# Quantised attention fed by pairs of row tiles in place of groups of four, with its queues' orders written anew

**Profiler page.** The page is one execution under the profiler, slowest core; times in us unless marked ns, Lnnn a source line. Parts: engine busy times, 40 slices in busy tenths (PEclk is TensorE's granted clock), DMA queues, the critical chain, the costliest instruction groups (busy, mean ns, idle before and its releaser), DMA issues.

```text
span 2340.5 us, 35011 instructions
## 1 busy us (share of the span) xinstructions
PE 2000.3 (85%) x12078; PEld 1370.6 (59%) x12078; DVE 1477.7 (63%) x4628; ACT 1093.6 (47%) x2672; POOL 736.1 (31%) x740
## 2 busy tenths in 40 slices
PE   4888888998999999788799998578787899998679
PEld 3555556776565554555557786467454466666546
DVE  6666536555565567777635874887677665666663
ACT  2333343545433332667512666677574225667232
POOL 3222133110222232225452653553433231111353
PEclk9999998999999999988899999789798899999899
DMA  6999702000100002101162456000320000000100
GB/s 241 329 329 333 239 1 86 19 19 1 59 1 1 1 1 88 47 19 52 43 261 66 143 154 210 1 1 13 112 83 32 1 1 17 1 1 1 39 1 37
DMA packets 40302, 180.38 MB, mean 77 GB/s; under 512 B 6816, under 2 KB 24352, under 8 KB 36992
## 3 DMA queue, kind: packets, MB, share of 16 engines
q1 hardware_dynamic: 32496, 157.04, 19.8%
q0 software_dynamic: 7632, 21.11, 2.6%
HBM read 154.93 MB, written 98.89 MB: 108 GB/s over the span
## 4 chain that ended last, share of the span: by engine, by line
PE 63%; DVE 17%; ACT 12%; POOL 4%; issue 3%; DMA 0%; DVEq 0%; POOLq 0%; SPq 0%; ACTq 0%
PE ps L216 40%; PE ps L739 5%; ACT BIG L816 4%; PE ps L711 3%; PE ps L758 3%; PE ps L1983 3%; PE ps L281 2%; ACT BIG L291 2%; PE ps L1995 1%; PE ps L845 1%; DVE BIG L291 1%; DVE XN L272 1%; PE ps L1355 1%; PE ps L3412 1%; DVE BIG L779 1%
## 5 line engine op out<-in xcount | busy, mean ns | idle before, releaser
L216 PE MATMUL ps<-BIG 128*128 128x256 f16 (+2 forms) x1616 | 339.9, 360 | 26.3 <-DVE BIG L2584 12.9
L816 ACT ACTIVATE BIG<-BIG,SML 128x256 f32<-128x256 f32 (+1 forms) x768 | 302.6, 482 | 20.7 <-DVE SML L779 20.6
L216 PEld LDWEIGHTS ps<-BIG 128*128 128x128 f16 (+1 forms) x1616 | 223.5, 140 | 120.1 <-issue 64.4
L291 ACT ACTIVATE BIG<-ps 128x512 f32<-128x512 f32 (+1 forms) x304 | 162.6, 570 | 219.8 <-PE ps L739 180.3
L739 PE MATMUL ps<-CST,BIG 128*128 128x128 f32 x1408 | 221.1, 293 | 49.2 <-ACT BIG L816 31.8
L739 PEld LDWEIGHTS ps<-CST,BIG 128*128 128x128 f32 x1408 | 163.3, 148 | 127.5 <-ACT BIG L816 79.9
L636 POOL TENSOR_TENSOR BIG<-BIG 128x512 f16<-128x512 f32 x120 | 142.3, 1187 | 276.7 <-ACT BIG L570 248.4
L216 PE MATMUL ps<-XN,BIG 128*128 128x512 f16 x864 | 203.8, 391 | 14.2 <-ACT BIG L547 5.3
L779 DVE CUSTOM_DVE_ANT_0 BIG<-ps,BIG 128x256 f32<-128x256 f32 x512 | 181.2, 419 | 27.4 <-PE ps L711 27.2
L220 POOL TENSOR_SCALAR SML<-SML 128x4 f32<-128x4 f32 (+1 forms) x88 | 25.2, 286 | 530.2 <-DVE SML L260 252.7
L291 DVE COPY BIG<-ps 128x512 f32<-128x512 f32 (+1 forms) x176 | 110.2, 638 | 95.0 <-PE ps L739 85.7
(11 more groups left out here) (402 smaller groups left out, 3832.0 us busy)
## 6 DMA issues: line engine op xcount, KB each, us to landing
slots<-in_zeros SPq DMA_DIRECT2D x28, 2640.0 KB, 68.3
WA<-slots SPq DMA_DIRECT2D x95, 132.0 KB, 2.2
BIG<-in_l1e SPq DMA_DIRECT2D x2, 4224.0 KB, 20.3
BIG<-spread SPq DMA_DIRECT2D x16, 512.0 KB, 5.7
BIG<-in_l0e SPq DMA_DIRECT2D x8, 768.0 KB, 8.0
BIG<-in_ctxT SPq DMA_DIRECT2D x8, 512.0 KB, 7.4
BIG<-in_ctxT SPq DMA_DIRECT2D x16, 256.0 KB, 3.0
BIG<-in_ctx SPq DMA_DIRECT2D x16, 256.0 KB, 3.4
```

What stands on the lines that cost most here:

```text
L216: m = T.e.matmul(ps, l, r, start=i == 0, stop=i == len(pairs) - 1)
L291: return q.e.activation(o, i, ACT.Copy) if q is A else q.e.tensor_copy(o, i)
L816: A.e.activation(s[:, q, 0:kn[q]], s[:, q, 0:kn[q]], ACT.Exp, bias=mx[:, q:q + 1], scale=-1.0).then_inc(*(A.sig("exp", p, n, i) if q else ...
```

**Old kernel.**

| what | value |
|---|---|
| median of 3 runs | 2339.57 us (2331.21 to 2342.12) |
| the profiled execution's own time | 2342.37 us |
| its span, first to last instruction | 2340.5 us |
| mean granted TensorE clock, of full speed | 0.937 |
| busy over the span: TensorE, VectorE, ScalarE, GpSimd | 2000.3, 1477.7, 1093.6, 736.1 us |
| end of the first sum of the combination | 1444.4 us after the span's start |
| first product of sublayer 7 | 1655.5 us after the span's start |

**Computes.**

```
x = x + L1_ffn(layernorm(x))          # 32 experts, the top 4 of each row, weighted and summed
x = x + L2_attn(layernorm(x))

def quant_dequant(x, maxval, type):    # blocks of 128 values
    s = max(abs(block)) / maxval
    return (block / s).astype(type) * s

def L2_attn(x):
    xd = qd_e4m3(x)                                          # first quantisation, "x1"
    xn = (xd - mean(xd)) / sqrt(var(xd) + 1e-5) * ln_w + ln_b
    q, k, v = qd_e4m3(xn) @ qd_e4m3(W).T                     # second quantisation, "x2"
    q, k = rope(q), rope(k)
    p = softmax(qd_e5m2(q) @ qd_e5m2(k).T / 16)
    return qd_e4m3(p @ v) @ qd_e4m3(Wo).T
```

**Patch.**

- The four groups of four tiles become eight pairs of two tiles (`pair_pe`, `pair_dve`, `pair_act`, `pair_pool`), each with its own part of the combination. The instructions of VectorE and GpSimd that took 128x1024 values take 128x512 and come twice as often; those on small columns come twice as often at half the width. ScalarE's instructions stay the same in number and shape, except for the copy of the transposed rows.
- A pair is transposed into one bank, and one engine copies it: ScalarE the even pairs, VectorE the odd ones (`xt6_copy`). A batch waits for its own pair (`("qt6", b)`) and no longer for a group.
- In place of `("mix", 7)`, the copies into XT and the batches wait for `("cmb", 0)` to `("cmb", 7)`, the last product of the combination and not the last addition. The transposes wait for neither. So that this holds for the banks, the ring of banks starts at bank 2, and banks 0 and 1 are taken last, after `("mix", 6)` and `("mix", 7)`.
- The addition of `lnb` moves from VectorE to GpSimd (`("lnw6", h)` and `("lnb6", h)` are the two new events around it).
- `ORDER_6` has new strings. 0 to 7 are now the pairs, 8 to f the batches 0 to 7. On TensorE the eight combinations come first, then pair 0's transposes and batch 0. Before, the batches were taken up in the order 0, 1, 2, 3, 6, 7, 4, 5, and batch 5 ended last; after, in the order 0, 1, 2, 3, 4, 6, 5, 7, and batch 6 ends last.

```diff
 ORDER_6 = {
-    "pe": "00112323044451556646477754645656563744a7a5a5676725bb888ba79a978a9b87ab988b9ba9a988bb99b9",
-    "dve": ("00010011201131220010110331230324435415264656437345367435674562563275246727aa55657527ab88b8"
-            "ab9a9a87797b87ab89a8b98b9ba989bbb99b99"),
-    "act": ("00001111202203312103310103023142145436546456372456563745463725756a672257a87a87abb8ab99878a"
-            "b9b8a9a9b88b9b99b9"),
-    "pool": "010102103144355662377342562a5a7b88b997a8b9b9",
+    "pe": ("012345670888192998a8aa388b9bb9884a9c9accb65eada9bdd9cbebeaca97fbcdffebcdefbdfdcefcfeddffee"
+            "d"),
+    "dve": ("0010120123123402013450120121324821834638597369783465846938458aa84659a7965b6b8596ab59a7cbc5"
+            "9ca7d7ae7bda79b9cbd9bca9e7efcdfefbbcbdcbfdefedfcdfefeddfded"),
+    "act": ("0120301412502136720341002418322834865963858984659a78ba8494695a7b6569a7abc9c9a7bdbca7abd9bc"
+            "eebcdfefcfbddecfcfedfdedffeed"),
+    "pool": "012031402015120213823843697934465aa846565bb657cc97d7eda79beffbcdfed",
 }
...
+        def combine_dve(c, h):
+            waits(V, ("cmb", h))
+            xx = X[:, 2 * h:2 * h + 2, :].rearrange("p t d -> p (t d)")
+            V.e.tensor_tensor(xx, xx, bank("cmb", h), ALU.add).then_inc(*V.sig("mix", h))
+            if after(5) == 6:
+                i = slice(2 * h, 2 * h + 2)
+                V.wait_ge(*V.last())
+                two_stats(X, h, ("mean6", h))
+                yield
+                waits(V, ("rstd6", h))
                 V.e.scalar_tensor_tensor(c["nmr"][:, i], mv[:, i, 0], -1.0, rstd[:, i], ALU.mult, ALU.mult).then_inc(
...
+        def two_stats(src, h, name):
+            for i in (2 * h, 2 * h + 1):
+                V.e.bn_stats(st6[:, i, :], src[:, i, :]).then_inc(*V.step())
+            V.wait_ge(*V.last())
+            for i in (2 * h, 2 * h + 1):
+                V.e.bn_aggr(mv[:, i, :], st6[:, i, :]).then_inc(*(V.sig(*name) if i % 2 else V.step()))
+
+        def two_roots(h, ready, name):
+            waits(G, (ready, h))
+            i = slice(2 * h, 2 * h + 2)
+            pow_half(rstd[:, i], mv[:, i, 1], 1.0, 1e-5, name, h)
...
+        def mixed():
+            return [("cmb", h) for h in range(B)] if 5 in phases else []
+
+        def xt6_copy(q, h):
+            waits(q, ("qt6_t", h), *mixed())
+            copy(q, XT[:, :, 256 * h:256 * h + 256], bank("qt6_t", h).rearrange("p (k n) -> p k n", k=2)).then_inc(
+                *q.sig("qt6", h))
...
-        def group_pe(c, g):
-            yield from combined(combine_pe, g)
-            waits(T, ("qd", ("x2", g)), *([("mix", 7)] if 5 in phases else []))
-            turn_tiles(c["ring"], "qt", XN, 6, g)
+        def pair_pe(c, h):
+            yield from combined(combine_pe, h)
+            waits(T, ("qd", ("x2", h)))
+            r, before = c["ring"].take(("qt6_t", h), ("qt6", h))
+            waits(T, *before)
+            four_turns(r, c["pair"][h]["x2"], T.sig("qt6_t", h))
...
             R = c["ring"]
-            R.i = 0
+            R.i = 2
+            if 5 in phases:
+                R.freed[0], R.freed[1] = (("mix", B - 2),), (("mix", B - 1),)
...
-            V.e.tensor_tensor(t["x4"], t["x4"], rows(W[6]["lnw"], 4), ALU.mult).then_inc(*V.step())
-            yield
-            V.wait_ge(*V.last())
-            V.e.tensor_tensor(t["x4"], t["x4"], rows(W[6]["lnb"], 4), ALU.add).then_inc(*V.step())
-            V.wait_ge(*V.last())
-            levels_dve(("x2", g), t["sl"], 8, E4, t["small"])
-            yield
-            grid_dve(("x2", g), t["y"], t["m"], 8, E4)
-            yield
-            norm_copy(V, 6, g, 1, "qt")
+            V.e.tensor_tensor(t["x2"], t["x2"], rows(W[6]["lnw"], 2), ALU.mult).then_inc(*V.sig("lnw6", h))
+            yield
+            waits(V, ("lnb6", h))
+            levels_dve(("x2", h), t["sl"], 4, E4, t["small"])
+            yield
+            grid_dve(("x2", h), t["y"], t["m"], 4, E4)
+            if h % 2:
+                yield
+                xt6_copy(V, h)
...
+        def pair_pool(c, h):
+            t = c["pair"][h]
+            yield from combined(combine_pool, h)
+            rounded(G, ("x1", h), t["y"], t["m"], 4)
+            yield
+            two_roots(h, "m6", "r6")
+            yield
+            waits(G, ("lnw6", h))
+            G.e.tensor_tensor(t["x2"], t["x2"], rows(W[6]["lnb"], 2), ALU.add).then_inc(*G.sig("lnb6", h))
+            yield
+            rounded(G, ("x2", h), t["y"], t["m"], 4)
```

More of the change, by code:

```diff
@@ L2000, in tiles_pe @@
             if after(5) != 6:
-                for g in range(NG):
-                    finish(combine_pe(c, g))
+                for h in range(B):
+                    finish(combine_pe(c, h))
         def table_5_dve(c):
@@ L2141, in combine_pe @@
+            if after(5) == 6:
+                waits(A, ("nmr", h))
+                for i in (2 * h, 2 * h + 1):
+                    A.e.activation(XN[:, i, :], X[:, i, :], ACT.Identity, bias=c["nmr"][:, i:i + 1],
+                                   scale=rstd[:, i:i + 1]).then_inc(*(A.sig("xn6", h) if i % 2 else A.step()))
+                yield
+        def combine_pe(c, h):
+            for t in (2 * h, 2 * h + 1):
                 waits(T, (f"y4_{t % 8}", t), ("diag", t))
                 if t % 2 == 0 and t >= 4:
-                    waits(T, ("mix", t // 2 - 2))
@@ L2144, in combine_pe @@
[L2144 to L2145 removed]
+                    waits(T, ("mix", h - 2))
+                m = group(PS[h % 2][:, t % 2 * 256:t % 2 * 256 + 256],
                           [(c["DG"][(4 * t + k) % 16], c["Y4"][t][:, k, :]) for k in range(4)])
[L2147 to L2167 removed]
@@ L2174, in combine_pool @@
+        def combine_pool(c, h):
+            if after(5) == 6:
+                two_roots(h, "mean6", "rstd6")
+            elif after(5) is not None and h % 2:
+                norm_root(after(5), h // 2)
+                norm_scale(G, after(5), h // 2)
             yield
@@ L2215, in l1_ffn_act @@
             if after(5) != 6:
-                for g in range(NG):
-                    finish(combine_act(c, g))
+                for h in range(B):
+                    finish(combine_act(c, h))
         def l1_ffn_pool(c):
@@ L2227, in l1_ffn_pool @@
             if after(5) != 6:
-                for g in range(NG):
-                    finish(combine_pool(c, g))
+                for h in range(B):
+                    finish(combine_pool(c, h))
         def shared_8():
@@ L2738, in shared_6 @@
                  "cc": W[6]["cc"].rearrange("p (h n) -> p h n", h=2), "ss": W[6]["ss"].rearrange("p (h n) -> p h n", h=2)}
[L2739 to L2745, removed]
+            c["pair"], c["batch"] = [], []
+            for h in range(B):
+                k, o = (3, 4, 6, 5)[h // 2], 1024 * (h % 2)
+                c["pair"].append(dict(
+                    y=works[k][:, o:o + 512].rearrange("p (b n) -> p b n", n=P), small=small[k][:, 12 * (h % 2):12 * (h % 2) + 12],
+                    m=works[k][:, o + 512:o + 1024].rearrange("p (b n) -> p b n", n=P), x2=XN[:, 2 * h:2 * h + 2, :],
+                    sl=XN[:, 2 * h:2 * h + 2, :].rearrange("p t (b n) -> p (t b) n", b=2)))
             for b in range(B):
@@ L2993, in batch_dve @@
             if b < 5 and 5 in phases:
-                waits(V, ("mix", 7))
+                waits(V, *mixed())
             if b >= 5:
@@ L3067, in batch_act @@
             if b < 5 and 5 in phases:
-                waits(A, ("mix", 7))
+                waits(A, *mixed())
             waits(A, ("vv", b))
@@ L3126, in batch_pool @@
             if b < 5 and 5 in phases:
-                waits(G, ("mix", 7))
+                waits(G, *mixed())
             for q in range(2):
@@ L3138, in l2_attn_pool @@
         def l2_attn_pool(c):
-            ordered(G, ORDER_6, [group_pool(c, g) for g in range(NG)] + [batch_pool(c, b) for b in range(B)])
+            ordered(G, ORDER_6, [pair_pool(c, h) for h in range(B)] + [batch_pool(c, b) for b in range(B)])
             if 7 in phases:
```

102 lines of the change are left out of this document (40 added, 62 removed), and 1 row of the table SIGNALS.

**Predicted.** No engine is full over the 211.1 us stretch; VectorE bounds its middle. Terms -4.8 + 0 + 3.2 + 3.1 - 5.8 = -4.3 us gave 2338.1 from the profiled 2342.37, or 2335 against the median 2339.57; range 2317 to 2348.

**Outcome.** New time over old: 0.9949, so faster.

| | before | after |
|---|---|---|
| median of 18 runs each | 2338.54 us (2330.54 to 2346.2) | 2324.82 us (2317.0 to 2335.89) |
| ratio, 95% interval | | 0.9949 [0.9934, 0.9963] |
| profiled execution, its span | 2342.37, 2340.5 us | 2321.37, 2319.3 us |
| first sum to sublayer 7's first product | 211.1 us | 201.05 us |

By the ratio it is 0.51% faster, just beyond the border of 0.5% that the prediction drew between the same (0.54) and faster (0.33), and the interval lies on both sides of that border. In the stretch -4.3 was forecast and -10.05 came. So some 6 of the 10 us are a miss in the stretch; the other 4 lie outside it, in code that nobody touched, and no term of the prediction speaks of them.

The account below looks back on a forecast made before the run.

Parts of the forecast that it names:

- A: Start of the batches: VectorE idle 14.4 us in place of 19.2, batch 0 beginning near 36.6 us; -4.8 us.
- E: End of the stretch: last addition to sublayer 7's first product takes about 3.2 us in place of 9.0; -5.8 us.
- C: Work added to VectorE by levels, grid, `lnw` and `nmr`, less the `lnb` additions gone; +3.2 us.
- D: GpSimd's 23.6 us of added work stops VectorE at 0.133 us per us; +3.1 us, bounds 0 and 18.8.
- B: Middle of the stretch, 1510 to 1610: VectorE-bound as before with the same 10.4% idle; 0 us.
- The removed wait for mix 7: Start: not the wait that ended last, since the first group's chain came 12 us later; costed at nothing by itself.
- (a): Start: higher TensorE clock, VectorE's two waits don't arise; -12.5 us, 2327, or -17.7 with B halved, 2322; chance 0.31.
- (b): VectorE stands 4 us at each copy of pairs 3, 5 and 7; +12, sum +7.7 us, 2347; chance 0.10.
- (c): GpSimd stops VectorE, D at its bound of 18.8 for 3.1; sum +11.4 us, 2351; chance 0.07.
- (d): Start: combination's last sum comes 10 us later, so no early start, A = 0; sum +0.5 us, 2340; chance 0.07.

Follow-up runs that it names:

- run 3: Changed kernel with the norm's bias addition back on VectorE in 128x512 pieces: 2325.4 us (ratio 0.993), stretch 204.9 us.
- run 4: Changed kernel with one more 128x512 GpSimd addition per pair, into a scratch tile nobody reads: 2326.24 us (ratio 0.9946), stretch 203.8 us.
- Run 5: Kernel before with only the norm's bias addition moved to GpSimd, in groups of four, 128x1024: 2333.97 us (ratio 0.998), stretch 210.1 us.
- run 2: Kernel before with batches 5 and 7 exchanged in all four orders, so batch 7 ends last: 2331.31 us (ratio 0.9944), stretch 205.5 us.
- run 1: Changed kernel with VectorE's norm of batches 4 and 5 again behind batch 6's last addition: 2336.37 us (ratio 0.9981), stretch 211.6 us.
- run 7: Run 6's kernel with copies, transposes and batches waiting for mix 7 and the ring starting at bank 0: 2331.84 us (ratio 0.9959), stretch 207.1 us.
- run 6: Changed kernel with additions 6 and 7 earlier on VectorE's queue: 2322.18 us (ratio 0.9905), stretch 200.3 us; repeated 2317.7 us (0.9924), stretch 200.5 us.
- run 8: Run 6's kernel with the rounding of the outputs of batches 5, 6 and 7 on VectorE, not GpSimd: 2330.67 us (ratio 0.9955), stretch 200.9 us.

**Why the prediction was right or wrong.**

**The place and the sign** were right: idle time goes at the start and at the end, VectorE gets more work, and the sum is a gain. Three terms were mis-sized: A and E by 6 and 5 us too little gain, C and D by 5 too little loss. By the account above they make -10.8 + 0.4 + 11.5 - 11.0 = -9.9, -10.05 with unrounded figures. That two were missed one way and the third the other way kept the miss at 6 us; that is luck in part, and in part one thing counted twice, as A shows.

**A, the start, was too small:** -4.8 forecast, -10.8 measured. Batch 0 begins at 40.3 us, in the 35 to 41 given. But the two waits put behind it, 4.2 for its rope and 4.0 for pair 1's copy, were 0 and 1.9. Not because TensorE was faster at that place: its clock there was 0.52, near the lower of its two levels. VectorE was later. From 1441 to 1482 the trace shows only one wait of it above 0.5 us (0.87), and when its queue came to the rope at 1477.64, 44.3 us after the first addition's start, the product was there. I had followed its steps by their undisturbed lengths. Up to there its instructions are some 11 us longer than the shortest of their lines (2.70 for two of 0.38 at 1455.79 is the largest case). So a part of what A won as idle time is time that D lost: VectorE counts as busy while it is stopped.

**B** (0) measured +0.4.

**C and D, work and stopping, were too small:** +6.3 forecast, +11.5 measured, and it was D. Busy time less count times the shortest of the line: 17.1 - 20 x 0.426 = 8.6 for L2809, 12.1 - 24 x 0.169 = 8.0 for L2794, 11.7 - 16 x 0.382 = 5.6 for L2994, with the smaller lines about 30. The same sum for before, with 0.67 for a 1024-wide grid instruction, is about 17.6. So D is about 12 where 3.1 was forecast (11 to 13, by how instructions that overlap are counted), and C is near nothing where +3.2 was forecast; why C came out smaller was not followed up. The step that failed is the rate: 0.133 us per us, four lines' standing over all of GpSimd's time before (0.18 with all lines), taken for the price of more. GpSimd's time rose by less than I reckoned, 16.1 for 23.6: the roots of two columns take 0.77 us and not the 1.02 of four, and the roundings added 1.9 for 4.8. Runs 3 and 4 measured 0.55 and 0.49 for a us more or less of it in the pairs' order. That makes 8 of the 12; the other 4 would be GpSimd's old work beside a VectorE that stands idle less, which no run shows by itself. Run 5 shows why a mean rate can't serve: it is 0, or less, where VectorE stands idle meanwhile.

The Trainium skill, "SBUF — State Buffer", section "Who interferes with whom", has the one engine blocked for the other's whole instruction. The single meetings agree (2.70 us at 1455.79, until GpSimd's second addition ended); as a price for all of GpSimd's added time it doesn't hold here: a us more cost VectorE about half a us in the pairs' order.

**E, the end, was near by itself and too small in its place:** -5.8 forecast, -5.5 in run 2, on the groups. That it came so near is luck in part: the tail fell to 1.7 us and not to the 3.2 reckoned, 7.3 in place of 5.8, and 1.8 went elsewhere. With pairs the end is -7.1 by the exposed norm (run 1), and -10.5 with the 3.4 of TensorE's lower clock in that run.

**The removed wait for mix 7,** "costed at nothing by itself", was right for the order of before, in which the groups' chain ended 12 us later. For the new order it was wrong: the pairs' chain is done before mix 7, and with the wait kept 6.8 us are lost (run 7). The forecast was saved by A, which was followed without that wait.

**The rivals.** (a) gave the time best (-12.5 in the stretch, -10.05 measured). Half of its condition was there: the granted clock was 0.95 over the combination (0.90 before), and the last sum took 3.69 us for 6.28. But that is not what won the time: at 6.28 that sum, begun at 1461.94, would still have ended ahead of pair 0's transposes at 1471.86, which waited 6.2 us for ScalarE's scaling back; the first products ran at 0.52; and the two waits went because VectorE came later. (b) is refuted: the later copies on VectorE waited 3.1 us in all, with pair 1's in it (what waited, for what: us in total, times, longest):

```profile
1433.35:1465.60 32.25, 26.51 (x112) 21.83 (x110) 28.30 (x72) 26.99 (x86) 17.22 (x24) 0.95 0.43 157
1461.94 3.69 PE L217 MATMUL ps<-BIG,XT 128*128 128x256 f32 x16 [1.36 <-DVE X L2154]
...
DVE XT L292 <- PE ps L2827: 3.1, 2, 1.9
```

(c), GpSimd stops VectorE, had the mechanism: the mean of the second grid instruction is twice that of before, which I had named as its sign, though that of subtract and scale rose by less (772 for 462) and that of the 128x2 instruction fell (322 for 840). It had two thirds of its price, about 12 of 18.8, and was outweighed by A and E. (d) is refuted by 40.3 us.

**What to carry to other kernels.**

When idle time on a queue is filled with smaller pieces, price the pieces with the neighbour's work beside them: an instruction that ran alone while its engine stood half idle will not run alone afterwards. Price the end of a stage apart from its start, and by an experiment on the old kernel: here a change of the last batch alone was worth half the gain, and without it the rest was worth 3 of 10 us at most. A wait that is hidden in the old order must be costed in the new one.

**What the runs showed of the hardware.**

- VectorE's small instructions suffer like its large ones: a 128x4 tensor_scalar takes 0.17 us, and 1.20 at most, about the length of a 128x512 addition of GpSimd (1.28).
- GpSimd's root takes 0.77 us in the mean for 128x2, 1.02 for 128x4.
- The same, untouched program ahead of the stretch ends up to 12 us earlier or later (1433.3 to 1445.2), along with a granted clock of 0.91 or 0.86 to 0.88 between 1000 and 1200. Behind the stretch the same program takes 678.0 to 680.6 us in seven of the twelve profiled executions and 684.2 to 685.0 in the other five, with a granted clock of 0.93 to 0.95 or of 0.90 to 0.91 in its first 100 us.
- The stretch between two named instructions repeated to 0.01 us for one kernel and to 0.2 us for another. But it isn't free of the clock: run 1 and the changed kernel, whose steps are the same up to 193 us, part by 1.3 us at 156 us, where TensorE's clock differs. A difference of 0.6 us in one stretch is weak evidence, unless the two timelines agree up to the first changed step, as those of runs 6 and 8 do up to 181 us.
